# Two-layer transformer on one core: respaced steps in the first layer's passes, and two units of scores made one pass early

### What is the reference?

```python
# layer 0: every score has a bias, and every key counts
h = layer_norm(x) * (1 + scale) + shift
q, k, v = split_heads(h @ Wqkv)
scores = q @ k.T / 4 - torus_dist * torus_scale[head]
x = x + (softmax(scores) @ v) @ Wout
x = x + gelu(layer_norm(x) @ W1 + b1) @ W2 + b2
# layer 1: masked keys, norms behind the products, gates
attn_out = softmax(where(mask, q @ k.T / 4, -inf)) @ v @ proj_w + proj_b
x = x + gate_msa * modulate(norm(attn_out))
x = x + gate_mlp * modulate(norm(gelu(x @ fc1_w + fc1_b) @ fc2_w + fc2_b))
```

### What was edited?

It rewrites the tables of dense work, of `down` products, of norms and of bias additions for the passes of layer 0. In passes after the first, steps 17 and 20, which hold four `up` products each, issue the scores of the following step between the second and the third product (`AMID`). Units 0 and 1 of the next pass are issued in steps 33 and 35 of this one (`AHEAD`), on TensorE and on VectorE. GpSimd's part of the next pass's first norm moves from behind unit 2 to behind unit 4. The amount of work is the same.

```diff
--- before.py
+++ after.py
@@ -51,16 +51,21 @@
 
 
 
-    FIRST = {0: [("v", 0)], 1: [("v", 1)], 2: [("t3", 0), ("t3", 1)], 4: [("v", 2)], 5: [("v", 3), ("t1", 0)],
-             6: [("t1", 1)], 7: [("wout", 0)], 8: [("wout", 1)], 9: [("wout", 2)], 10: [("wout", 3)],
-             11: [("qk", 0)], 12: [("qk", 1)], 13: [("qk", 2)], 14: [("qk", 3)], 15: [("t2", 0), ("t2", 1)],
-             17: [("up", 0), ("up", 1), ("up", 2), ("up", 3)], 21: [("up", 4), ("up", 5), ("up", 6), ("up", 7)],
-             27: [("down", 0)], 30: [("down", 1)], 32: [("down", 2)], 35: [("down", 3)]}
+    FIRST = {0: [("v", 0)], 1: [("v", 1)], 2: [("t3", 0), ("t3", 1)], 3: [("v", 2)], 4: [("v", 3)],
+             5: [("wout", 0)], 6: [("wout", 1)], 8: [("t1", 0), ("wout", 2)], 9: [("t1", 1)], 10: [("wout", 3)],
+             12: [("qk", 0)], 13: [("qk", 1)], 14: [("qk", 2)], 15: [("t2", 0), ("t2", 1)],
+             17: [("up", 0), ("up", 1), ("up", 2), ("up", 3)], 18: [("qk", 3)],
+             20: [("up", 4), ("up", 5), ("up", 6), ("up", 7)],
+             24: [("down", 0)], 28: [("down", 1)], 31: [("down", 2)], 35: [("down", 3)]}
+
+    AMID = (17, 20)
+
+    AHEAD = {33: 0, 35: 1}
     STEPS = UNITS + 5
-    FIRST_DOWN = {25: (0, 2), 26: (2, 5), 27: (5, 8), 28: (8, 12), 29: (12, 14), 30: (14, 17), 31: (17, 20),
-                  32: (20, 24), 33: (24, 26), 34: (26, 29), 35: (29, 32)}
-    FIRST_NORM = {2: ("stats", 0), 4: ("norm", 0), 11: ("stats", 1), 13: ("norm", 1)}
-    ADD_BIAS = {14: 0, 15: 1, 16: 2, 17: 3}
+    FIRST_DOWN = {21: (0, 3), 22: (3, 5), 23: (5, 6), 24: (6, 9), 25: (9, 12), 26: (12, 14), 27: (14, 15), 28: (15, 18),
+                  29: (18, 20), 30: (20, 22), 31: (22, 24), 32: (24, 27), 33: (27, 28), 34: (28, 30), 35: (30, 32)}
+    FIRST_NORM = {4: ("stats", 0), 6: ("norm", 0), 11: ("stats", 1), 13: ("norm", 1)}
+    ADD_BIAS = {17: 0, 18: 1, 20: 2, 21: 3}
 
 
 
@@ -88,6 +93,13 @@
     TURN = 2
     FRONT = ("t1", "qk")
     BACK = ("t3", "wout", "t2", "up", "down")
+
+    def begun(n, u):
+
+        return 0 < n < B and u in AHEAD.values()
+
+    def amid(n, k):
+        return n > 0 and k in AMID
 
     def bias_by_act(u):
         return u % 4 == 3
@@ -724,7 +736,7 @@
                         subtract_max(n, k)
                         if k + 2 < UNITS and not bias_by_act(k + 2):
                             make_bias(n, k + 2)
-                        if k == 2 and n + 1 < B:
+                        if k == 4 and n + 1 < B:
                             inverse_std(n + 1, 0)
                         if k == 11 and n > 0:
                             inverse_std(n - 1, 1)
@@ -1000,15 +1012,19 @@
                     return
                 table, down = (FIRST, FIRST_DOWN) if n < B else (ANY, ANY_DOWN)
                 for k in range(STEPS):
-                    if k < UNITS:
+                    if k < UNITS and not begun(n, k) and not (n < B and amid(n, k - 1)):
                         scores(n, k)
+                    if n + 1 < B and k in AHEAD:
+                        scores(n + 1, AHEAD[k])
                     if k >= ATTEND and (k - ATTEND) % 4 == 0 and (k - ATTEND) // 4 < GQ:
                         attend(n, (k - ATTEND) // 4)
                     if TURN <= k < TURN + UNITS:
                         turn_unit(n, k - TURN)
                     if k >= TOKENS and (k - TOKENS) % 4 == 0:
                         to_tokens(n, (k - TOKENS) // 4)
-                    for piece, m in pieces(table, k, n):
+                    for i, (piece, m) in enumerate(pieces(table, k, n)):
+                        if n < B and amid(n, k) and i == 2:
+                            scores(n, k + 1)
                         dense(piece, m)
                     if n > 0 and k in down:
                         down_chunks(n - 1, *down[k])
@@ -1525,8 +1541,10 @@
                 for k in range(STEPS):
                     if k >= DIVIDE and (k - DIVIDE) % 4 == 0:
                         divide(n, (k - DIVIDE) // 4)
-                    if k < UNITS:
+                    if k < UNITS and not begun(n, k):
                         shift_scores(n, k)
+                    if n + 1 < B and k in AHEAD:
+                        shift_scores(n + 1, AHEAD[k])
                     for piece, m in pieces(table, k - 1, n):
                         dense(piece, m)
                     if n < B and k in FIRST_NORM:
```

### Where does the old version spend its time?

How to read it: one execution, slowest core, us unless ns; L and a number is a source line. 1 busy time by engine, 2 the same in 40 slices (tenths; PEclk the granted TensorE clock), 3 DMA queues, 4 the chain that set the end, 5 groups by cost and what they waited for, 6 DMA issues and landing times. The chain is left out here.

```text
span 1445.7 us, 24552 instructions
## 1 busy us (share of the span) xinstructions
PE 1310.9 (91%) x8789; PEld 1000.0 (69%) x8789; DVE 800.9 (55%) x2240; ACT 770.5 (53%) x1262; POOL 754.8 (52%) x939
## 2 busy tenths in 40 slices
PE   4898999999999999999999997889888888888887
PEld 3576777777777777777777776666666666665656
DVE  4766745746645645645644743474545646464452
ACT  3565764664665664665665662544545344454432
POOL 3788866876876875876876771020413223140323
PEclk9899999999999999999999999999999999999888
DMA  8432222222222222222223224443424242433100
GB/s 259 131 120 55 73 93 65 68 89 67 70 86 67 72 83 67 75 81 68 77 77 101 71 72 126 152 135 115 145 76 158 64 153 87 130 112 91 45 2 29
DMA packets 98259, 133.98 MB, mean 93 GB/s; under 512 B 16802, under 2 KB 51498, under 8 KB 98130
## 3 DMA queue, kind: packets, MB, share of 16 engines
q1 hardware_dynamic: 96850, 131.80, 30.4%
q10 hardware_dynamic: 1280, 0.53, 0.1%
HBM read 72.64 MB, written 58.75 MB: 91 GB/s over the span
## 5 line engine op out<-in xcount | busy, mean ns | idle before, releaser
L619 POOL TENSOR_SCALAR shifted<-shifted,row_max 128x512 f32<-128x512 f32 x512 | 358.9, 714 | 222.7 <-DVE row_max L1382 220.4
L1382 DVE CUSTOM_DVE_ANT_0 shifted<-score,bias 128x512 f32<-128x512 f32 x512 | 332.6, 687 | 255.9 <-PE score L857 163.6
L1093 ACT ACTIVATE probs<-turned 128x512 f32<-128x512 f32 x512 | 278.2, 596 | 211.5 <-PE turned L869 209.9
L869 PE MATMUL turned<-ident,shifted 128*128 128x128 f32 x2048 | 270.3, 275 | 6.8 <-POOL shifted L619 6.0
L869 PEld LDWEIGHTS turned<-ident,shifted 128*128 128x128 f32 x2048 | 233.8, 141 | 55.5 <-issue 26.4
L785 PE MATMUL dense<-w_down,hidden 128*128 128x256 f32 x1024 | 250.4, 381 | 0.8 <-ACT hidden L1074 0.8
L612 POOL TENSOR_SCALAR bias<-dist,scale 128x1024 f32<-128x1024 f32 x192 | 218.8, 1140 | 13.9 <-DMA down_bias<-in_L_cond_b 13.9
L857 PE MATMUL score<-k_rows,q_rows 97*128 97x512 f32 x512 | 205.1, 456 | 21.8 <-DVE row_max L1382 10.3
L785 PEld LDWEIGHTS dense<-w_down,hidden 128*128 128x128 f32 x1024 | 182.5, 190 | 32.5 <-issue 9.6
L765 PE MATMUL dense<-feat_m,w_up 128*128 128x512 f32 x768 | 188.9, 401 | 3.4 <-ACT hidden L1074 1.8
L765 PEld LDWEIGHTS dense<-feat_m,w_up 128*128 128x128 f32 x768 | 144.7, 192 | 37.2 <-ACT hidden L1074 5.2
(11 more groups left out here) (138 smaller groups left out, 1550.4 us busy)
## 6 DMA issues: line engine op xcount, KB each, us to landing
qk_rows<-qk_high SPq DMA_DIRECT2D x128, 256.0 KB
q_rows<-qk_rows SPq DMA_DIRECT2D x64, 384.0 KB
qk_rows<-qk_low SPq DMA_DIRECT2D x64, 256.0 KB
k_rows<-qk_rows SPq DMA_DIRECT2D x68, 192.0 KB
x_in_t<-in_x SPq DMA_DIRECT2D x8, 512.0 KB, 3.9
x_res<-in_x SPq DMA_DIRECT2D x8, 512.0 KB, 5.5
x_mid<-x_norm SPq DMA_DIRECT2D x8, 512.0 KB, 3.3
x_in_t<-x_mid SPq DMA_DIRECT2D x8, 512.0 KB, 3.9
```

The lines of the kernel that those rows point to most:

```text
L619: ins = pool.tensor_scalar(shifted[:, u % 3, i, :], shifted[:, u % 3, i, :], -1.0, row_max[:, t % 6:t % 6 + 1], ALU.mult, ALU.add)
L869: mm = pe.transpose(turned_bank[z % 2][:, HALF * kk + P * i:HALF * kk + P * i + P], shifted[:, u % 3, i, P * kt:P * kt + P], ident[:, :])
L1093: act.activation(probs[:, u % RING, 2 * pair:2 * pair + 2, :], turned_bank[z % 2][:, :].rearrange("p (a c) -> p a c", a=2), ACT.Exp)\
L1382: dve.tensor_tensor_reduce(shifted[:, u % 3, i, :], score_bank[t % 2], bias[:, u % 2, i, :], 1.0, 3.0e38, ALU.add, ALU.min, row_max[:, t % ...
```

### What were the times without the change?

| what | before |
|---|---|
| median of 3 runs | 1450.1 us |
| profiled execution, its own time | 1447.55 us |
| its span | 1445.7 us |
| TensorE (PE) busy | 1310.9 us, 91% |
| VectorE (DVE) busy | 800.9 us, 55% |
| ScalarE (ACT) busy | 770.5 us, 53% |
| GpSimd (POOL) busy | 754.8 us, 52% |
| mean granted TensorE clock | 0.98 |

### Did it help?

Faster: a run takes 1.7% less time than it did.

The kernel after takes 1424.7 us (median of 4 runs, 1422.8 to 1425.5) against 1448.7 us for the kernel before in the same session: ratio 0.9832, 95% interval 0.9809 to 0.9854.

A forecast was written before the change was run, and what follows sets the result against it. TensorE was taken to bound the layer-0 passes; winning two thirds of its 4.2 us idle time a pass, 7 x 2.8 = 19 us, gave 1450 - 19 = 1431 us, range 1420 to 1443.

The forecast's parts named there:

- only this idle time can be won: Layer-0 passes: TensorE's idle time, 4.2 us a pass, is all there is to win, about 29 us over seven passes.
- two thirds of the idle time: Seven layer-0 passes: two thirds of TensorE's idle time comes back, 2.8 us a pass, 19 us in all.
- the opening and the norm: Pass start: early units 0 and 1 start VectorE and GpSimd sooner; norm transposes get slack; TensorE idles 0.69 and 0.62 us there.
- the third idle place: 0.97 us at 282 us, GpSimd and VectorE full; later bias additions and scores between gelu products feed VectorE sooner.
- The strongest way to the other side: Denser steps 2 to 6 and early down: new waits 1 us a pass above gains, about 1457 us; chance of slower 0.06.

The follow-up runs named there:

- early units alone: The kernel before with only units 0 and 1 of the next pass issued in steps 33 and 35 added; 1442.5 us, ratio 0.9950.

### Why was the prediction right, and which of its steps failed?

**The main cause is as foreseen in kind.** TensorE bounds the layer-0 passes, the amount of work is unchanged, and the change gives it something else to do where it had run ahead of the engines behind it. A pass went from 107.6 to 104.3 us, and the layer-0 part carries the whole of the 24.7 us by which the profiled span fell. Counted from start to start of the matmuls, less the usual distance of each form, TensorE lost 11.3 us a pass before and 8.0 after: the same 3.3 us. The forecast was 1431 us in a range of 1420 to 1443; measured were 1424.7 us. Taking single parts of the change back names what carries it: without the two units issued in the last pass's tail a pass is 1.7 us longer (kernel 1433.8 us), with the norm two steps earlier 1.4 us longer (1432.7 us), with the down products four steps later 1.8 us longer (1436.4 us). Together that is 4.9 us where the change wins 3.3. These need not add up, since each part was taken back among tables made for all of them: with the down products put back, steps 22 to 25 lose 2.2 us, more than the 1.4 before the change. Against the gains stand 1.6 us a pass given back, 0.5 in steps 6 to 8 and 1.1 in steps 9 to 16, the latter about equally at steps 10 and 14. With the second half of the pass changed alone (kernel 1442.6 us) as much was lost in steps 9 to 16, nearly all at step 14, from which the product was moved away. In the full change step 14 has a product; there the norm ahead of it takes 2.29 us of VectorE instead of 1.44. No run separates the two.

**Failed: "only this idle time can be won", some 29 us.** The prediction took TensorE's idle time, 4.2 us a pass, as all there was to win. (Its window held the head of a sixth pass as well; five whole passes have 19.6 us of it, 3.9 each.) In a usual pass idle time fell by 2.0 us a pass (107.61 - 103.90 = 3.71 before, 104.35 - 102.63 = 1.72 after), and the other 1.3 us came out of busy time with the same products executed. A score product is shown as running for about 455 ns, but the next one can start 238 ns after it (start to start, in this trace); a wait that ends within the remainder shows no idle time. Where VectorE is behind, the second score of a pair starts 0.61 us after the first: 0.37 us are lost, and 0.12 us show as idle. The Trainium skill says under "Perfetto Trace Analysis", section "Tensor Engine Instruction (MATMUL, LD_WEIGHTS)", that the profiler's end of a matmul is estimated, from the instruction's size and an SBUF delay. Under "TensorE: Matmul & The Clock Gate", section "Step-by-step: what each phase is for", the Trainium skill says that one matmul drains while the next fills. The trace agrees with the overlap, by the 455 ns shown and the 238 ns from start to start. The 11.3 us a pass lost before, counted in this way, are three times the idle time.

**Mis-sized: two thirds of the idle time, 2.8 us a pass, 19 us in all** (7 x 2.8 is 19.6). Measured were 3.3 us a pass over the seven passes, 23 us, and 24 us for the kernel. Of idle time alone 2.0 us a pass came back, less than the 2.8; the hidden 1.3 us, which the sum did not have, made up for it. The first pass, which the sum left out too, gave 2.8 us, of which a longer start took back 0.95. So the forecast lies as near as it does in part by luck.

**Held: the opening and the norm.** Units 0 and 1 in the old tail cleared the 1.4 us that TensorE lost there (put back into their own pass, they lose 1.4 us again), and the waits for the norm's transposes, 4.3 us in five passes, vanished.

**Failed: the third idle place.** Moving the bias additions and putting scores between gelu products was to relieve the wait before the transposes of step 17, which the prediction put down to GpSimd and VectorE. It is 0.9 us before and after, and the engine that ends it is ScalarE. The profile names GpSimd as the releaser, but the subtraction that ends there is of unit 16, and step 17 transposes unit 15, whose subtraction was done 4 us earlier (at 271.8). By the kernel's `turn_unit` these transposes also wait until ScalarE has taken the exponentials of the first tile of unit 14, whose PSUM bank they overwrite. ScalarE first works through two tiles of the second norm's output, and finishes those exponentials at 275.75, just before the transposes start. Timelines of the kernel after:

```profile
270.40 1.36 POOL L631 TENSOR_SCALAR shifted<-shifted,row_max 128x512 f32<-128x512 f32 x2
...
272.49 0.79 ACT L1067 ACTIVATE hidden<-dense,ln_gb 128x512 f32<-128x512 f32 x1
273.30 0.63 ACT L1070 ACTIVATE feat_m<-hidden 128x512 fp32r<-128x512 f32 x1
273.84 0.76 ACT L1067 ACTIVATE hidden<-dense,ln_gb 128x512 f32<-128x512 f32 x1
274.64 0.63 ACT L1070 ACTIVATE feat_m<-hidden 128x512 fp32r<-128x512 f32 x1
275.17 1.06 ACT L1109 ACTIVATE probs<-turned 128x512 f32<-128x512 f32 x2
...
275.90 1.06 PE L881 MATMUL turned<-ident,shifted 128*128 128x128 f32 x8 [0.86 <-POOL shifted L631]
```

In the kernel before, the same exponentials end at 283.77 and the transposes start at 283.91. The change touches none of this, and step 16 has no dense work for TensorE.

**Not foreseen: where the second half's gain lies.** The prediction feared a new wait from starting the down products one step behind the last gelu. It was the opposite: steps 18 to 25 lost 2.8 us a pass before and 0.95 after. In steps 22 to 25 the early down products do it: put back, they let TensorE wait 1.2 us in one piece for exponentials that ScalarE can take only after a table load of 1.28 us. In steps 18 to 21 they do not; which of the products or bias additions moved there wins the 0.9 us was not separated. The scores amid the gelu products, named in the prediction as a help, have no part in it: without them the kernel takes 1423.4 us and a pass the same 104.3 us.

**The strongest way to the other side** was new waits, in the denser steps 2 to 6 and at the gelu products, of 1 us a pass more than is won. At both places TensorE loses less than before. New waits came in steps 7 to 16 instead, 1.6 us a pass, against gains of 4.9 us.

**Open:** what costs the 1.1 us in steps 9 to 16, the places of the qk products or the longer norm, and whether they could be kept; no run moved either by itself.

### What carries over to other kernels?

When one engine bounds a pipelined loop and others feed it, count its loss from start to start of its instructions against the usual spacing, not only by idle time: short waits hide under the modelled end of the matmul before. Then look for steps where it has little independent work while a side engine has a long uninterrupted block (here a norm of some 3 us on VectorE, and on ScalarE a table load with the exponentials behind it); move the long block away from the short steps, and fill the short steps with work that depends on neither. Taking work out of one step to fill another costs at the old place, so check both, and start the next iteration's first units in the tail of this one. Hold the releaser that a profile names against the waits in the program: the wait before step 17 was named after GpSimd and belonged to ScalarE.

### What did the runs show of the hardware that was not expected?

- TensorE's clock can fall after a short lull, and does not each time. With the early units alone, TensorE was busy for 2.67 of 4.0 us with a longest wait of 1.2 us, and the granted clock was then 0.51 for 3.5 us, which made that pass 1.6 us longer (108.2 against 106.6). In the pass before it TensorE was busy for 2.65 of the same 4.0 us, and the clock stayed at 1.00. It fell in three of the six middle passes, which have the same order of work; after the full change the clock is 1.00 in the six middle passes.
- One and the same norm instruction on VectorE (128x256, f32) took between 395 and 1203 ns in the kernel after; on the second norm's source it averaged 419 ns in the middle passes of the kernel before and 631 in those of the kernel after. The traces show what goes with it: over five middle passes of each kernel, the 20 of 80 such instructions beside which GpSimd ran nothing took 395 to 404 ns, and all others 407 to 1203 ns. So respacing changes the durations of instructions, too, by what runs beside them. That GpSimd stretches them is read from this; no run took its work away.
